# Fourier mixer and feed-forward block: side work placed by minimum distances, two column buffers, one PSUM bank for the up product

### What is the reference?

```python
def _L0_conv_ref(x, w1, b1, w2, b2):          # x: (4, 64, 64, 384), 8 blocks of 48 channels
    xf = jnp.fft.rfft2(x, axes=(1, 2), norm='ortho')
    ...
    o1r = gelu(einsum(xr, w1[0]) - einsum(xi, w1[1]) + b1[0])
    o1i = gelu(einsum(xi, w1[0]) + einsum(xr, w1[1]) + b1[1])
    ...
    o2r = _softshrink(o2r, SPARSITY)
    o2i = _softshrink(o2i, SPARSITY)
    ...
    return jnp.fft.irfft2(xc, s=(H, W), axes=(1, 2), norm='ortho')

x = x + _L0_conv_ref(_ln_c(x), L0_conv_w1, L0_conv_b1, L0_conv_w2, L0_conv_b2)
t = _to_tokens(x)
h = gelu(einsum('td,hd->th', _ln_t(t), in_weight) + in_bias)      # 384 -> 1536
t = t + einsum('th,ho->to', h, out_weight)                        # 1536 -> 384
```

### What was edited?

- The side work of images 1 to 3 is no longer spread evenly from a list. Each item is put at the first place where all that it needs was placed at least a given number of places earlier; each place takes at most one item of TensorE, and the first W-DFT and H-DFT items of each batch and group open at given places.
- x is normalised in place, with three buffers in rotation (five for image 0) where there were two for raw x and two for normalised x.
- Columns have two buffers of their own for all images; before, images 1 to 3 had one.
- The shuffle runs on two chunks of channels at a time, 256 DMAs of double size instead of 512, and is an item of its own; the stores of the spectrum and the loads of the inverse take two DMAs each instead of four, by another layout of the two tensors in DRAM.
- The up product has one PSUM bank, so it waits for the Gelu of the step before it; side work rotates over three banks.
- The loads of the feed-forward weights come one group later, and the first W-DFT of image 1 is moved ahead of the loop.

```diff
-XBUF = 4
+XBUF = 3
+PBUF = XBUF + 2
...
-    out += [(CL, 0, 0), (CL, 1, 0), (WL, 0, 0), (WOL, 0, 0)]
+    out += [(CL, 0, 0), (CL, 1, 0)]
     groups = list(range(PER_IMG))
-    extra = {1: [(MG, i, 0) for i in range(4)], 2: [(MG, i, 0) for i in range(4, 8)], 3: [(SC, 0, 0)]}
-    split_at = {}
+    extra = {1: [(WL, 0, 0), (WOL, 0, 0)], 2: [(MG, i, 0) for i in range(4)], 3: [(MG, i, 0) for i in range(4, 8)],
+             4: [(SC, 0, 0)]}
...
+    out += [(XL, PER_IMG, 0), (XL, PER_IMG + 1, 0), (XL, PER_IMG + 2, 0), (VL, 0, 0), (ST, PER_IMG, 0), (NM, PER_IMG, 0)]
+    out += [(IW, 0, 0), (IW, 0, 1), (AG, 0, 0), (NX, 0, 0), (WD, PER_IMG, 0), (WD, PER_IMG, 1), (XH, 0, 0)]
...
+PACE_W = {1: (0, 3), 2: (156, 6), 3: (310, 9)}
+PACE_G = {1: (24, 12), 2: (200, 18), 3: (376, 20)}
+STAGES = (IH, NL2, L2, NL1, L1, NHD, HD)
+EARLY = (CL, XL, SH, NSH, YS, VS, LO, NLO)
+LATE = (ST, NM)
...
+def after(kind, n, q):
+
+    img = n * PER_IMG
+    if kind == XL:
+        return [(WD, n - XBUF, 1, 1)]
+    if kind == ST:
+        return [(XL, n, 0, 3)]
+    if kind == NM:
+        return [(ST, n, 0, 2)]
+    if kind == WD:
+        return [(NM, n, 0, 1), (YS, n - 2, 0, 1), (YS, n - 1, 0, 0)] if q == 0 else [(WD, n, 0, 1)]
+    if kind == YS:
+        return [(WD, n, 1, 1)]
+    if kind == CL:
+        return [(CL, n - 1, 0, 1), (HD, n - 2, 3, 1)] + [(NHD, (n - 2) // PER_IMG, 0, 1)] * nyq(n - 2) + [(YS, n + PER_IMG - 1, 0, 2)] * nyq(n)
+    if kind == HD:
+        return [(HD, n, q - 1, 1), (CL, n, 0, 3), (SH, n - 1, q // 2, 2), (HD, n - 1, 3, 1)]
+    if kind == SH:
+        return [(HD, n, 2 * q + 1, 1), (L1, n - 1, 2 * q + 1, 1)]
+    if kind == L1:
+        return [(L1, n, q - 1, 1), (SH, n, q // 2, 2), (LO, n, q - 2, 0), (LO, n - 1, 2 + q, 0), (L1, n - 1, 3, 1)]
+    if kind == LO:
+        return [(L1, n, q, 1), (L2, n - 1, q // 2 * 2 + 1, 1)]
+    if kind == L2:
+        return [(L2, n, q - 1, 1), (LO, n, q // 2 * 2 + 1, 1), (IH, n - 1, q % 2, 1), (L2, n - 1, 3, 1)] + [
+                    (NL2, (n - 1) // PER_IMG, q, 1)] * (nyq(n - 1) and q < 2)
+    if kind == IH:
+        return [(IH, n, 0, 1)] * q + [(L2, n, 2 + q, 2), (VS, n - 1, q, 2), (IH, n - 1, 1, 1)] + [
+            (NL2, n // PER_IMG, 1, 2)] * nyq(n)
+    if kind == VS:
+        return [(IH, n, q, 1)]
+    if kind == NHD:
+        return [(HD, img, 3, 1)]
+    if kind == NSH:
+        return [(NHD, n, 0, 1)]
+    if kind == NL1:
+        return [(NSH, n, 0, 2)]
+    if kind == NLO:
+        return [(NL1, n, 0, 1)]
+    return [(NLO, n, 0, 1), (L2, img, 2 + q, 1)] + [(NL2, n, 0, 1)] * q
...
+    for item in prologue():
+        todo.pop(item, None)
+    put = {}
+    busy = False
+    for p, key in enumerate(keys):
+        def ready(item):
+            return p >= opens.get(item, 0) and all(
+                pred[0:3] not in todo and p >= put.get(pred[0:3], -99) + pred[3] for pred in after(*item))
+
+        def take(kinds):
+            for item in sorted(i for i in todo if i[0] in kinds and ready(i)):
+                at[key] += [item]
+                put[item] = p
+                del todo[item]
+
+        for kind in EARLY:
+            take([kind])
+        was, busy = busy, any(i[0] in ON_PE for i in at[key])
+        pick = [i for i in todo if i[0] in ON_PE and not busy and ready(i) and not (i[0] in PAIRED and key[2] == 1 and was)]
+        if pick:
+            best = min(pick, key=lambda i: (i[0] != WD, todo[i], i[1] if i[0] in (IH, L2, L1, HD) else i[1] * PER_IMG,
+                                            STAGES.index(i[0]) if i[0] in STAGES else 0, i[2]))
+            at[key] += [best]
+            put[best] = p
+            del todo[best]
+            busy = True
+        for kind in LATE:
+            take([kind])
...
+SIDE_BANKS = (1, 6, 7)
+DOWN_BANKS = (2, 3, 4, 5)
...
-        at[key], turn = give(items, [6, 7], turn)
+        at[key], turn = give(items, SIDE_BANKS, turn)
...
-    Y = nc.dram_tensor("spectrum_w", [2, H, B, HALF, 2 * C], F16, kind="Internal").ap()
...
+    Y = nc.dram_tensor("spectrum_w", [B, HALF, 2, H, 2 * C], F16, kind="Internal").ap()
+    V = nc.dram_tensor("inverse_h", [B, HALF, 2, H, C], F32, kind="Internal").ap()
...
-        stage_x = sb("stage_x", [P, 4, TPB, C])
...
-        x1n = stage_x[:, 2:4]
...
+        stage_x = sb("stage_x", [P, XBUF, TPB, C])
...
-        cols_sb = sb("cols", [P, UG, 2 * C], F16)
...
-        gf = sb("gf", [P, 2, CCH, 2, FQ], F16)
...
-        l1in = sb("l1in", [P, 2, NB, FQ], F16)
...
+        cols_sb = sb("cols", [P, 2, UG, 2 * C], F16)
...
+        gf = sb("gf", [P, CCH, 2, 2, FQ], F16)
...
+        l1in = sb("l1in", [P, NB, 2, FQ], F16)
...
-            return y1[:, 0] if g < PER_IMG and g % 2 == 1 else cols_sb[:, :, :]
...
+            return cols_sb[:, g % 2]
...
                 sp.wait_ge(y_evac, (n + 1) * TPB)
                 for th in range(2):
-                    for r in range(2):
-                        i = th * 2 + r
-                        sp.dma_start(rows_of(Y, n, r, th), y1[i * HALF:(i + 1) * HALF, p]).then_inc(y_stored[p], DMA)
+                    sp.dma_start(rows_of(Y, n, th), y1[th * HT:(th + 1) * HT, p]).then_inc(y_stored[p], DMA)
...
-                held = g - 2 if g < PER_IMG else g - 1
+                held = g - 2
...
-            def shuffle(g, q):
-
-                sp.wait_ge(g_evac, g * CCH + q + 1)
+            def shuffle(g, half):
+
+                sp.wait_ge(g_evac, g * CCH + 2 * half + 2)
                 if g >= 1:
-                    sp.wait_ge(l1_done, (g - 1) * CCH + q + 1)
+                    sp.wait_ge(l1_done, (g - 1) * CCH + 2 * half + 2)
                 for r in range(2):
                     for j in range(2):
-                        sp.dma_start(l1in[r * BS:(r + 1) * BS, :, 2 * q + j, :],
-                                     gf[j * BS:(j + 1) * BS, :, q, r, :]).then_inc(l1_in[q], DMA)
+                        blocks = slice(4 * half + j, 4 * half + j + 3, 2)
+                        sp.dma_start(l1in[r * BS:(r + 1) * BS, blocks],
+                                     gf[j * BS:(j + 1) * BS, 2 * half:2 * half + 2, r]).then_inc(l1_in[half], DMA)
...
-                if n >= 2:
-                    act.wait_ge(wdft_done, (n - 1) * 2 * TPB)
-                if n == PER_IMG:
-                    act.wait_ge(win_T, KT * MT)
                 for t in range(TPB):
-                    act.activation(x1n[:, p, t], x1t(n)[:, t], ACT.Identity, bias=shift1[:, s, t:t + 1],
+                    act.activation(x1t(n)[:, t], x1t(n)[:, t], ACT.Identity, bias=shift1[:, s, t:t + 1],
...
-                pe.wait_ge(l1_in[q], (g + 1) * 4 * DMA)
...
+                pe.wait_ge(l1_in[q // 2], (g + 1) * 4 * DMA)
...
-                    act.activation(h32[m % HBUF], bank[m % 2][:, 0:NT], ACT.Gelu, bias=bin_sb[:, m:m + 1],
+                    act.activation(h32[m % HBUF], bank[0][:, 0:NT], ACT.Gelu, bias=bin_sb[:, m:m + 1],
...
-                if c >= 2:
-                    pe.wait_ge(gelu_done, c - 1)
+                if c >= 1:
+                    pe.wait_ge(gelu_done, c)
...
-                    mm = pe.matmul(bank[m % 2][:, 0:NT].rearrange("p (t n) -> p t n", t=TPB), w[:, k, hid], xa[:, s, :, k],
+                    mm = pe.matmul(bank[0][:, 0:NT].rearrange("p (t n) -> p t n", t=TPB), w[:, k, hid], xa[:, s, :, k],
```

More of the change, by code:

```diff
@@ L54 @@
 NHD, NL1, NL2 = "Nyquist H-DFT", "Nyquist L1", "Nyquist L2"
-XL, ST, NM, YS, CL, CLH, LO, NLO, VS = (
+XL, ST, NM, YS, CL, CLH, SH, NSH, LO, NLO, VS = (
     "x load", "x stats", "x normalise", "spectrum store", "columns load", "first columns load",
-    "layer 1 split", "Nyquist layer 1 split", "inverse store")
+    "shuffle", "Nyquist shuffle", "layer 1 split", "Nyquist layer 1 split", "inverse store")
 VL, VLH, X3, OUT, AG, NX, XH = (
@@ L113, in prologue @@
         spare = list(extra.get(s, []))
-        if 4 <= s < 10:
-            spare += [(WO, i, 0) for i in range((s - 4) * 6, (s - 3) * 6)]
+        if 5 <= s < 11:
+            spare += [(WO, i, 0) for i in range((s - 5) * 6, (s - 4) * 6)]
         if s >= 8:
@@ L185, in slots @@
 def slots():
-    at = {(n, m, half): [] for n in range(NBATCH) for m in range(MT) for half in range(2)}
+    keys = sorted((n, m, half) for n in range(NBATCH) for m in range(MT) for half in range(2))
+    at = {key: [] for key in keys}
     for n in range(NBATCH):
[L188 to L202, removed]
@@ L203, in slots @@
-    return at
+        for place, items in fixed(n).items():
+            at[(n,) + place] += items
+    todo, opens = {}, {}
+    for b in range(1, B):
+        for i in range(PER_IMG):
+            n = b * PER_IMG + i
+            for kind, parts in ((XL, 1), (ST, 1), (NM, 1), (WD, 2), (YS, 1), (CL, 1), (HD, 4), (SH, 2), (L1, 4), (LO, 4),
+                                (L2, 4), (IH, 2), (VS, 2)):
+                for q in range(parts):
+                    todo[kind, n, q] = b
+            opens[WD, n, 0] = PACE_W[b][0] + i * PACE_W[b][1]
```

(38 more changed lines are left out.)

94 lines of the change are left out of this document (45 added, 49 removed).

### What did one profiled run look like?

How to read it: one execution, slowest core, us unless ns; L and a number is a source line. 1 busy time by engine, 2 the same in 40 slices (tenths; PEclk the granted TensorE clock), 3 DMA queues, 4 the chain that set the end, 5 groups by cost and what they waited for, 6 DMA issues and landing times.

```text
span 2328.6 us, 34980 instructions
## 1 busy us (share of the span) xinstructions
PE 2063.8 (89%) x13732; PEld 1138.8 (49%) x13732; DVE 1194.0 (51%) x2370; ACT 849.7 (36%) x1407; POOL 174.2 (7%) x303
## 2 busy tenths in 40 slices
PE   3585878999899878999899987899899999999999
PEld 0563335555555334555555533455555555555554
DVE  7465554454455554545445565454445545454553
ACT  5364432443434332433344344243333432222221
POOL 2153110000000110000000011000000000000000
PEclk8797889999999988999999998999999999999999
DMA  8654363324332544222343354432322322322220
GB/s 240 184 160 138 94 168 91 92 84 108 85 85 75 156 136 126 62 82 82 97 121 89 90 142 110 114 106 58 106 86 85 89 82 64 73 77 60 55 67 29
DMA packets 274176, 235.72 MB, mean 101 GB/s; under 512 B 127316, under 2 KB 261592, under 8 KB 274012
## 3 DMA queue, kind: packets, MB, share of 16 engines
q1 hardware_dynamic: 273996, 233.46, 36.5%
q10 hardware_dynamic: 16, 0.02, 0.0%
HBM read 106.79 MB, written 75.50 MB: 78 GB/s over the span
## 4 chain that ended last, share of the span: by engine, by line
PE 66%; DMA 10%; SPq 8%; DVE 7%; ACT 3%; POOL 3%; issue 3%; DVEq 0%; POOLq 0%; ACTq 0%
PE bank L1228 27%; PE bank L1240 24%; PE bank L1077 8%; SPq L469 5%; DMA cols<-spectrum_w 3%; PE bank L1067 3%; PE bank L1141 3%; DVE stats L669 2%; ACT stage_x L916 2%; DMA x<-x_dram 2%; DMA out_dram<-x 1%; POOL rstd L597 1%; DMA stage_x<-x_dram 1%; SPq L542 1%; DMA region_in<-x3s 1%
## 5 line engine op out<-in xcount | busy, mean ns | idle before, releaser
L1240 PE MATMUL bank<-wout_hi,region_out 128*128 128x384 f16 x3072 | 821.8, 330 | 0.0
L1228 PE MATMUL bank<-region_in,win_hi 128*128 128x512 f16 x2304 | 712.9, 392 | 24.9 <-DMA region_in<-x3s 24.9
L1051 ACT ACTIVATE region_out<-bank,bin_sb,down 128x512 f32<-128x512 f32 x384 | 298.3, 777 | 813.9 <-PE bank L1228 811.3
L1240 PE MATMUL bank<-wout_lo,region_out 128*128 128x384 f16 x1536 | 505.7, 329 | 0.0
L1228 PE MATMUL bank<-region_in,win_lo 128*128 128x512 f16 x1152 | 450.8, 391 | 0.0
L1240 PEld LDWEIGHTS bank<-wout_hi,region_out 128*128 128x128 f16 x3072 | 303.7, 99 | 258.1 <-issue 69.3
L839 DVE TENSOR_SCALAR region_out<-region_out,up 128x512 f16<-128x512 f32 x384 | 184.7, 481 | 403.9 <-ACT region_out L1051 403.7
L1228 PEld LDWEIGHTS bank<-region_in,win_hi 128*128 128x128 f16 x2304 | 219.7, 100 | 285.0 <-issue 80.2
L841 DVE SCALAR_TENSOR_TENSOR region_out<-region_out,up 128x512 f16<-128x512 f32 x384 | 288.5, 751 | 13.6
L1240 PEld LDWEIGHTS bank<-wout_lo,region_out 128*128 128x128 f16 x1536 | 152.1, 99 | 97.0 <-issue 5.6
L762 DVE SCALAR_TENSOR_TENSOR gf<-bank,gf 96x512 f16<-96x512 f32 x128 | 87.7, 685 | 204.0 <-ACT gf L937 203.9
(11 more groups left out here) (92 smaller groups left out, 1555.6 us busy)
## 6 DMA issues: line engine op xcount, KB each, us to landing
x<-x_dram SPq DMA_DIRECT2D x36, 768.0 KB, 5.0
spectrum_w<-y SPq DMA_DIRECT2D x128, 192.0 KB, 3.5
l1in<-gf SPq DMA_DIRECT2D x512, 48.0 KB, 2.0
out_dram<-x SPq DMA_DIRECT2D x32, 768.0 KB, 3.8
inverse_h<-y SPq DMA_DIRECT2D x62, 384.0 KB
region_in<-inverse_h SPq DMA_DIRECT2D x124, 192.0 KB
stage_x<-x_dram SPq DMA_DIRECT2D x27, 768.0 KB, 6.9
cols<-spectrum_w SPq DMA_DIRECT2D x27, 768.0 KB, 4.6
```

Of the source, the lines that this page charges most:

```text
L1051: act.activation(h32[m % HBUF], bank[m % 2][:, 0:NT], ACT.Gelu, bias=bin_sb[:, m:m + 1], scale=down[:, 0:1]).then_inc(gelu_done, 1)
L1228: mm = pe.matmul(bank[m % 2][:, 0:NT].rearrange("p (t n) -> p t n", t=TPB), w[:, k, hid], xa[:, s, :, k], start=(i == 0), stop=(i == last))
L1240: mm = pe.matmul(bank[2 + t][:, 0:C], h16[m % HBUF][:, s, t * P:(t + 1) * P], w[:, m], start=(m == 0 and part == 0), stop=(m == MT - 1 and ...
```

### How fast was the old version?

| | |
|---|---|
| median of 3 runs | 2330.93 us (2326.88 to 2333.09) |
| the profiled execution | 2330.37 us |
| its span in the profile | 2328.6 us |
| TensorE busy | 2063.8 us (89%) |
| VectorE busy | 1194.0 us (51%) |
| ScalarE busy | 849.7 us (36%) |
| GpSimd busy | 174.2 us (7%) |
| mean granted TensorE clock | 0.944 |
| mean of one Gelu on ScalarE (line 1051, 384 of them) | 777 ns |
| DMA packets, bytes | 274176, 235.72 MB |
| chain that ended last | TensorE 66%, DMA 10%, issue of DMAs 8%, VectorE 7% |

### What did the forecast say?

TensorE was taken to set the pace in the feed-forward loop, idling mostly on three waits. The sum was written 2331 - 70 (waits) - 40 (clock) + 10 (single up bank) = 2211 us; predicted 2210 us, range 2150 to 2285.

### Faster or slower?

Run time went down by 4.6%.

The changed kernel took 2222.78 us (median of 4 runs, 2221.5 to 2228.72) against 2331.35 us for the kernel before: a ratio of 0.9542, 95% interval 0.952 to 0.9564. So 108.6 us went.

A forecast was written before the change was run, and what follows sets the result against it.

The forecast's parts named there:

- A second column buffer lets a load run a whole group ahead: Feed-forward loop: only an image's first columns load stays exposed; part of 70 us off 92 us of x and columns waits.
- A third x buffer and the distances start that chain earlier: Loop: load, statistics, normalise and W-DFT start earlier, cutting the 47.7 us x wait; part of the 70 us taken off.
- Fewer and larger shuffle DMAs shorten the issue: Loop's shuffle DMAs: shorter issue, counted within the 70 us taken off waits for x and columns; no size of its own.
- I add 10 us: Up product's single bank: 0.78 us Gelu fits in the 2.06 us down product unless ScalarE is late; 10 us cost.
- The clock follows the waits: TensorE's granted clock in the loop rises towards 1.00 as waits go; 40 us off for the whole loop.
- The third wait stays: TensorE's 11.5 us wait for transposed tokens, counted from 420 us on, is not removed by the change.
- The part ahead of the loop: Before the feed-forward loop: gains from x buffers equal losses from shuffles waiting for pairs; zero net.
- The strongest way to the other side: Late ScalarE Gelus make TensorE wait some 0.5 us in each of 384 steps; some 2410 us; slower given 0.08.

### Why was the prediction right in its time and wrong in its reasons?

**The main cause.** The change takes the last shuffle DMAs of a group out of the place ahead of the next columns load in the instruction queue of SyncE. These DMAs wait for layer 1 of the group before, so the load had to stand behind that wait and behind the issue of the DMAs. With the shuffle as an item of its own and nothing else of the change, the kernel before took 2245.5 us against 2337.3 (ratio 0.9608, interval 0.9581 to 0.9636). That is 92 us, where the whole change brought 108.6. The wait of TensorE for columns fell from 58.2 to 11.8 us and the queue's own waits at the shuffle from 549 to 192 us, and the granted clock in the stretches from 1000 and from 1480 us rose from 0.97 and 0.95 to 0.99. That edit also issues the shuffles of two chunks together; order and pairing were not separated. But a load that was issued 13 us after the start of the H-DFT that frees its buffer was issued 0.9 us after it then, and that is the order's doing.

**The sum.** 2210 us was forecast and 2222.8 measured. The prediction took 70 us off for waits and 40 for the clock and added 10 for the single bank of the up product. That makes 2231 us; the 2211 that it wrote comes out only if the 10 are taken off as well. So as it was meant the sum lies 8 us above the measured time, and as it was written 12 us below. Idle time in the loop fell by 73 us and busy time, through the clock, by 36.6, so both large terms were the right size. For the waits that is luck: 123 us of waits for x and columns went, not 70, and 74 us of new waits came, for shuffled data and the split of layer 1, of which the prediction had nothing.

**"A second column buffer lets a load run a whole group ahead": wrong, and the main step that failed.** The buffer alone in the kernel before gave 2334.6 against 2334.1 us and left 59.9 us of waits for columns; with one buffer's wait put back for two images of the changed kernel it took 2220.8 us. The row "TensorE waits for the columns load" names the transfer that came last, not what held its issue. SyncE's own waits answer that: 549 us in the loop at the shuffle's wait for layer 1, and no row at all for a columns load that waits for its buffer. The diff showed the new place of the shuffle, and the prediction passed over it. With the order changed, SyncE does wait for the one buffer, 57.8 us in the loop. What a second one is worth then was tried once, in the changed kernel with the old even spread of side work: 2227.2 us with two and 2234.7 with one buffer's wait, not clear of noise.

**"A third x buffer and the distances start that chain earlier": the wait went, and it was worth nothing net.** The wait for the normalised x went from 71.3 to 2.8 us, and came back whole, 75.0 us, when the side work of the changed kernel was spread evenly by the old list, with all three x buffers kept. So the buffer alone removes none of it. Nor do the sizes of the distances: with all of them cut to one that wait stayed away. What does it is that the new list normalises a batch four places or more ahead of its W-DFT in 22 of 23 cases. But the kernel with the even spread took 2227.2 us, as fast as the change. The new list leaves layer 1 only two places behind its shuffle in most cases, and waits of 58.6 us for shuffled data and 15.7 us for the split of layer 1 take the place of those for x. With all distances cut to one the kernel took 2387.3 us, slower than before. Whether the new list works with two x buffers was not tried.

**"Fewer and larger shuffle DMAs shorten the issue": right in sign.** With 512 again in place of 256 the changed kernel with the even spread took 2253.7 us instead of 2227.2, and 12 to 19 us of it, by three profiles, lie ahead of the loop. Yet the waits for columns did not return (17.2 against 12.1 us), so this was not how the columns came early.

**"I add 10 us" for the single up bank: mis-sized, and of the other sign.** TensorE waited 1.8 us for a Gelu in the changed kernel, as the 2.06 us of a down product hide the 0.78 us of a Gelu. And the new banks, one for the up product and three for side work, took the kernel before to 2308.8 us from 2334.1 by themselves (ratio 0.9902, interval 0.9874 to 0.9929). The reverse, the old banks in the changed kernel, gave 2234.9 against 2222.8 us, which is not clear of noise. The parts do not add up (92 and 25 exceed 108.6); that they fill partly the same idle time is the likely reason and was not tried.

**The clock follows the waits: right.** In the loop the granted clock rose from 0.96 to 0.98. **"The third wait stays": wrong.** TensorE's wait for transposed tokens inside the loop fell from 11.5 us to nothing. It did so too with the shuffle's order alone, while the column buffer alone left 13.0 us and the banks alone 11.9 us, so that transfer, too, had stood behind the queue's wait. **"The part ahead of the loop": zero, and it was**, 227.4 and 228.2 us, though the loop's start was put at 420 us, which left 193 us of loop out of the rows of waits. **The strongest way to the other side**, a late ScalarE that the single bank exposes, did not come, but it is real: with the distances cut to one TensorE waited 38.4 us for a Gelu.

### What carries over to other kernels?

When an engine waits for a DMA, look next at what the queue that issues it did just before. Here that queue waited for something else ahead of the DMA; a new order cured it (92 us), and another buffer did nothing. Place a DMA that has to wait for a late consumer behind those that do not. When side work is placed by distances, each distance has to cover the queue ahead of a transfer as well as the transfer, or the wait moves to the next link, as 58.6 us of waits for shuffled data did here.

### What did the runs show of the hardware?

Issuing a shuffle DMA held SyncE's queue for 0.60 us at the median, whether it carried 48 or 96 KB, while the median from issue to landing went only from 2.0 to 2.5 us; a transposing DMA held the queue for 1.7 us before and 1.6 us after. Beside a landing time of 2.0 us an issue of 0.6 us is not small: the 16 shuffle DMAs of one group took 9.6 us of the queue (16 x 0.60), more than four times the landing of one. A DMA that waits holds all behind it: in 9.5 us of waiting at a shuffle SyncE issued nothing, and two transposing DMAs, a further shuffle and a columns load went out only after it.
